# Softmax exponents scaled by ScalarE ahead of the attention product, leaky sums and maximum issued one step sooner

## The diff under test

The division by the row's sum moves from VectorE, behind the attention product, to ScalarE, ahead of the transposes: four copies per group with a scale of one value per partition. `hp` is no longer written; the exponential of ELU and the last addition read the product from PSUM. VectorE issues the leaky sum and the maximum of group `s + 2` at the end of slot `s`, where it issued those of `s + 1` at the start of it. PE takes the router's logits ahead of the transposes of `p`, and the rank matmuls ahead of the product with `w_gnn`. ScalarE's exponential of the routing gap moves to the start of the next slot, and its float16 copy of the rows to the middle of the slot. The semaphore `s_hp` goes, `s_pn` comes.

```diff
--- before.py
+++ after.py
@@ -206,7 +206,7 @@
         s_att_ps = sem("s_att_ps")
         s_rsm = sem("s_rsm")
         s_rtot = sem("s_rtot")
-        s_hp = sem("s_hp")
+        s_pn = sem("s_pn")
         s_ex = sem("s_ex")
         s_elu = sem("s_elu")
         s_x1 = sem("s_x1")
@@ -496,10 +496,13 @@
                         last = act.activation(p[:, q, b, :], p[:, q, b, :], ACT.Exp, bias=nmx[:, q, b:b + 1],
                                               accum_out=sm[:, q, b:b + 1])
                     last.then_inc(s_p, 1)
+                if routes(s - 1, (k + 3) % 4):
+                    act.wait_ge(s_gap, (s - 4) // BG + 1)
+                    act.activation(egap[:, :], gap[:, :], ACT.Exp).then_inc(s_egap, 1)
                 g, q = s, k % 2
                 if group(g):
-                    act.wait_ge(s_hp, g + 1)
-                    act.activation(ex[:, q, :, :], hp[:, q, :, :], ACT.Exp).then_inc(s_ex, 1)
+                    act.wait_ge(s_att_ps, g + 1)
+                    act.activation(ex[:, q, :, :], ps_att, ACT.Exp).then_inc(s_ex, 1)
                 g, q = s - 2, k % 2
                 if group(g):
                     act.wait_ge(s_xT_ps, g + 1)
@@ -518,6 +521,20 @@
                     if since(g, 2):
                         act.wait_ge(s_leaky, g - 1)
                     act.activation(e_sc[:, q, :, :], ps_s, ACT.Relu, scale=SLOPE - 1.0).then_inc(s_relu, 1)
+                g, q = s + 1, (k + 1) % 2
+                if group(g):
+                    act.wait_ge(s_rsm, g + 1)
+                    act.nop(nofuse=True)
+                    for b in range(GB):
+                        last = act.activation(p[:, q, b, :], p[:, q, b, :], ACT.Copy, scale=rsm[:, q, b:b + 1])
+                    last.then_inc(s_pn, 1)
+                g, q, kg = s - 2, k % 2, (k + 2) % 4
+                if group(g):
+                    act.wait_ge(s_xn, g + 1)
+                    if since(g, 4):
+                        act.wait_ge(s_scat[kg], (g - kg) * 32)
+                    hi = row_out[:, kg, :, 0:D // 2].bitcast(F16)
+                    act.copy(hi[:, :, 0:D - 1], xn[:, q, :, 0:D - 1]).then_inc(s_xn_hi, 1)
                 g, q = s + 1, (k + 1) % 2
                 if group(g):
                     act.wait_ge(s_pT_ps, g + 1)
@@ -551,16 +568,6 @@
                     if since(g, 2):
                         act.wait_ge(s_s_ps, g - 1)
                     act.copy(hT[:, q, :, :], ps_hT).then_inc(s_hT, 1)
-                if routes(s, k):
-                    act.wait_ge(s_gap, j + 1)
-                    act.activation(egap[:, :], gap[:, :], ACT.Exp).then_inc(s_egap, 1)
-                g, q, kg = s - 2, k % 2, (k + 2) % 4
-                if group(g):
-                    act.wait_ge(s_xn, g + 1)
-                    if since(g, 4):
-                        act.wait_ge(s_scat[kg], (g - kg) * 32)
-                    hi = row_out[:, kg, :, 0:D // 2].bitcast(F16)
-                    act.copy(hi[:, :, 0:D - 1], xn[:, q, :, 0:D - 1]).then_inc(s_xn_hi, 1)
             phase_a(act, slot)
             for e in range(E):
                 v = slice(e * H, (e + 1) * H)
@@ -737,33 +744,17 @@
                 v = veps[:, q1, :]
                 if roots:
                     r = Chain(dve, s_root, (s + 3) * 8, 8)
-                if group(s):
-                    dve.wait_ge(s_p, s + 1)
-                    dve.reciprocal(rsm[:, q, :], sm[:, q, :]).then_inc(s_rsm, 1)
                 if roots:
                     dve.wait_ge(s_veps, s + 4)
                 if group(s - 1):
                     dve.reciprocal(rec2[:, :], v[:, GB:2 * GB]).then_inc(s_rec2, 1)
-                if group(s + 1):
-                    dve.wait_ge(s_relu, s + 2)
-                    if since(s, 1):
-                        dve.wait_ge(s_pT_ps, s)
-                    dve.tensor_tensor(p[:, q1, :, :], ps_s, e_sc[:, q1, :, :], ALU.add).then_inc(s_leaky, 1)
                 if group(s - 1):
                     dve.wait_ge(s_rec2, s)
                     dve.tensor_scalar(v[:, 2 * GB:], rec2[:, :], -EPS, 1.0 + EPS, ALU.mult, ALU.add).then_inc(s_vqe, 1)
-                if group(s + 1):
-                    dve.wait_ge(s_leaky, s + 2)
-                    dve.tensor_reduce(nmx[:, q1, :], p[:, q1, :, :], AXX, ALU.max, negate=True).then_inc(s_nmx, 1)
                 if group(s - 1):
                     dve.wait_ge(s_vqe, s)
                 if roots:
                     r.step(dve.tensor_scalar(guess[:, :].bitcast(I32), v.bitcast(I32), -0.5, GUESS, ALU.mult, ALU.add))
-                if group(s):
-                    dve.wait_ge(s_rsm, s + 1)
-                    dve.wait_ge(s_att_ps, s + 1)
-                    dve.tensor_tensor(hp[:, q, :, :], ps_att, spread(rsm[:, q, :], [128, GB, D], 2),
-                                      ALU.mult).then_inc(s_hp, 1)
                 if roots:
                     r.wait()
                     r.step(dve.tensor_tensor(root[:, :], guess[:, :], guess[:, :], ALU.mult))
@@ -782,6 +773,9 @@
                 if group(g):
                     dve.wait_ge(s_xn_hi, g + 1)
                     dve.tensor_tensor(lo[:, :, 0:D - 1], xn[:, q1, :, 0:D - 1], hi[:, :, 0:D - 1], ALU.subtract).then_inc(s_xn_lo, 1)
+                if group(s + 1):
+                    dve.wait_ge(s_p, s + 2)
+                    dve.reciprocal(rsm[:, q1, :], sm[:, q1, :]).then_inc(s_rsm, 1)
                 if roots:
                     r.wait()
                     r.step(dve.tensor_tensor(guess[:, :], root[:, :], root[:, :], ALU.mult))
@@ -807,7 +801,7 @@
                                       ALU.mult).then_inc(s_rtot, 1)
                 if group(s):
                     dve.wait_ge(s_elu, s + 1)
-                    dve.scalar_tensor_tensor(x1[:, of(s), :], hp[:, q, :, :], 0.0, x1[:, of(s), :],
+                    dve.scalar_tensor_tensor(x1[:, of(s), :], ps_att, 0.0, x1[:, of(s), :],
                                              ALU.max, ALU.add).then_inc(s_x1, 1)
                 if group(s - 1):
                     dve.wait_ge(s_rtot, s)
@@ -815,9 +809,17 @@
                     dve.scalar_tensor_tensor(nbias[:, q1, :].rearrange("p (l b) -> p l b", l=2), mv[:, q1, :, :, 0], -1.0,
                                              rinv[:, q1, 0:2 * GB].rearrange("p (l b) -> p l b", l=2),
                                              ALU.mult, ALU.mult).then_inc(s_nbias, 1)
+                if group(s + 2):
+                    dve.wait_ge(s_relu, s + 3)
+                    if since(s, 0):
+                        dve.wait_ge(s_pT_ps, s + 1)
+                    dve.tensor_tensor(p[:, q, :, :], ps_s, e_sc[:, q, :, :], ALU.add).then_inc(s_leaky, 1)
                 if group(s) and not routes(s, k):
                     dve.wait_ge(s_x1, s + 1)
                     stats(s, q, st2, s_stats2)
+                if group(s + 2):
+                    dve.wait_ge(s_leaky, s + 3)
+                    dve.tensor_reduce(nmx[:, q, :], p[:, q, :, :], AXX, ALU.max, negate=True).then_inc(s_nmx, 1)
                 if group(s) and not routes(s, k):
                     mean_variance(s, q, st2, 1, s_stats2, s_aggr2)
                 if routes(s, k):
@@ -960,7 +962,7 @@
                 pe.wait_ge(s_w_staged, 16 * 2 * E)
                 pe.wait_ge(s_fold, 2)
                 pe.wait_ge(s_b1_l, 1)
-                for s_read in {0: (s_hT,), 1: (s_wh,), 2: (s_leaky,), 3: (s_pT,), 4: (s_hp,), 5: (s_xT,), 6: (s_l,)}.get(e, ()):
+                for s_read in {0: (s_hT,), 1: (s_wh,), 2: (s_leaky,), 3: (s_pT,), 4: (s_x1,), 5: (s_xT,), 6: (s_l,)}.get(e, ()):
                     pe.wait_ge(s_read, NG)
                 if e >= 7:
                     pe.wait_ge(s_w_lo, 2 * (e - 7) + 1)
@@ -995,12 +997,6 @@
                     for b in range(GB):
                         last = pe.matmul(ps_s[:, b, :], hT[:, q, b, :], wa1_rep[:, :], start=False, stop=b == GB - 1)
                     last.then_inc(s_s_ps, 1)
-                g, q = s + 1, (k + 1) % 2
-                if group(g):
-                    pe.wait_ge(s_p, g + 1)
-                    if since(g, 1):
-                        pe.wait_ge(s_pT, g)
-                    transposes(ps_pT, p, q).then_inc(s_pT_ps, 1)
                 g, q = s - 2, k % 2
                 if group(g):
                     pe.wait_ge(s_xT, g + 1)
@@ -1011,10 +1007,16 @@
                     last.then_inc(s_l_ps, 1)
                 g, q = s + 1, (k + 1) % 2
                 if group(g):
+                    pe.wait_ge(s_pn, g + 1)
+                    if since(g, 1):
+                        pe.wait_ge(s_pT, g)
+                    transposes(ps_pT, p, q).then_inc(s_pT_ps, 1)
+                g, q = s + 1, (k + 1) % 2
+                if group(g):
                     pe.wait_ge(s_pT, g + 1)
                     pe.wait_ge(s_wh, g + 1)
                     if since(g, 1):
-                        pe.wait_ge(s_hp, g)
+                        pe.wait_ge(s_x1, g)
                     for b in range(GB):
```

(16 more changed lines are left out.)

## The program it belongs to

```python
def layernorm(x):                                  # eps 1e-5, no scale or shift
    m = x.mean(-1, keepdims=True); v = x.var(-1, keepdims=True)
    return (x - m) / sqrt(v + eps)

# x (128, 128, 128) float32; adj (128, 128)
h = layernorm(x)
Wh = h @ W                                         # (128, 128)
e = leaky_relu((Wh @ a1)[:, :, None] + (Wh @ a2)[:, None, :], 0.2)
e = where((adj > 0) | eye, e, -inf)
x = x + elu(softmax(e) @ Wh)

t = x.reshape(16384, 128)
top_p, top_idx = top_k(softmax(t @ Wr + br), 2)    # 8 experts
weights = top_p / top_p.sum(-1, keepdims=True)
xe = layernorm(t) * ln_g[e] + ln_b[e]              # for each expert e
y = gelu(xe @ W1[e] + b1[e]) @ W2[e] + b2[e]       # W1 (128, 512), W2 (512, 128)
out = x + (weights * the two chosen y).sum()
```

## Where the time went without the edit

| | |
|---|---|
| median of 3 runs | 890.37 us (888.57 to 890.87) |
| the profiled execution | 890.82 us, its span 889.1 us |
| PE busy | 669.3 us (75%) |
| VectorE (DVE) busy | 668.7 us (75%) |
| ScalarE (ACT) busy | 553.0 us (62%) |
| GpSimd (POOL) busy | 556.0 us (63%) |
| row scatters, first start | 71.8 us |
| row scatters, last start | 421.0 us |

### Its profile

One profiled execution on the slowest core, in us unless ns is written; L12 is line 12 of the kernel. 1 busy time (PEld: TensorE's weight loads), 2 busy tenths in 40 slices (PEclk: granted clock), 3 DMA queues, 4 the chain that ended last, 5 costly groups with the idle time before them and its releaser, 6 DMA issues.

```text
span 889.1 us, 23337 instructions
## 1 busy us (share of the span) xinstructions
PE 669.3 (75%) x6594; PEld 572.5 (64%) x6595; DVE 668.7 (75%) x2419; ACT 553.0 (62%) x1043; POOL 556.0 (63%) x552
## 2 busy tenths in 40 slices
PE   3787777777777776575699999999999999992000
PEld 2566555666566655421598999999999999991000
DVE  4688988888988898956377777777777777772890
ACT  2687777777777777433476777777777777770000
POOL 1016677777677777777077777777777777776000
PEclk9887988887988799555799999999999999996555
DMA  6743111111111111113345444444444444441999
GB/s 189 209 137 109 50 50 50 50 50 50 43 54 53 50 48 55 49 53 107 53 87 96 94 93 99 96 92 96 101 97 98 100 93 96 94 87 42 421 408 283
DMA packets 172245, 92.93 MB, mean 105 GB/s; under 512 B 121208, under 2 KB 160781, under 8 KB 170144
## 3 DMA queue, kind: packets, MB, share of 16 engines
q1 hardware_dynamic: 138656, 49.81, 23.2%
q0 software_dynamic: 16896, 34.12, 12.2%
q10 hardware_dynamic: 16640, 8.39, 3.2%
HBM read 30.74 MB, written 44.73 MB: 85 GB/s over the span
## 4 chain that ended last, share of the span: by engine, by line
issue 26%; POOL 24%; DVE 15%; ACT 14%; PE 12%; DMA 4%; POOLq 1%; SPq 0%; ACTq 0%; DVEq 0%
POOL y_d L481 21%; ACT arena L534 5%; ACT arena L545 5%; PE ps L1039 4%; POOL rows_d L471 3%; PE ps L973 3%; PE ps L994 2%; DMA w2h<-y_d 2%; DVE x L810 1%; DVE st L645 1%; ACT arena L496 1%; PE ps L996 1%; DVE x L947 1%; DVE arena L751 1%; DVE x L949 1%
## 5 line engine op out<-in xcount | busy, mean ns | idle before, releaser
L481 POOL DMA_INDIRECT y_d<-w_stage,y_idx x272 | 290.5, 1068 | 106.0 <-issue 106.0
L471 POOL DMA_INDIRECT rows_d<-row_out,idx x256 | 259.6, 1014 | 113.4 <-issue 90.5
L581 ACT ACTIVATE arena<-ps 128x1024 f32<-128x1024 f32 x136 | 138.8, 1021 | 102.9 <-PE ps L1093 100.6
L1106 PE MATMUL ps<-w2h,arena 128*128 x2176 | 198.2, 220 | 3.7 <-DVE arena L921 3.7
L1106 PE MATMUL ps<-w2l,arena 128*128 x1088 | 192.3, 220 | 0.0
L1106 PEld LDWEIGHTS ps<-w2h,arena 128*128 128x128 f16 x2176 | 165.1, 98 | 11.7 <-issue 4.4
L921 DVE TENSOR_TENSOR arena<-arena 128x1024 f16<-128x1024 f32 x136 | 161.1, 1222 | 13.0 <-ACT arena L585 12.9
L1091 PE MATMUL ps<-w_stage,w1h 128*128 128x256 f16 x544 | 149.5, 275 | 18.9 <-DMA w_stage<-rows_d 17.6
L1092 PE MATMUL ps<-w_stage,w1h 128*128 128x256 f16 x544 | 149.4, 275 | 0.0
L1093 PE MATMUL ps<-w_stage,w1l 128*128 128x256 f16 x544 | 149.3, 274 | 0.0
L585 ACT CAST arena<-arena 128x1024 f16<-128x1024 f32 x136 | 142.2, 1046 | 7.9
(11 more groups left out here) (170 smaller groups left out, 1191.4 us busy)
## 6 DMA issues: line engine op xcount, KB each, us to landing
x<-in_x_dram SPq DMA_DIRECT2D x16, 512.0 KB, 3.8
out_dram<-x ACTq DMA_DIRECT2D x16, 512.0 KB, 6.2
y_d<-w_stage,y_idx POOLq DMA_INDIRECT x272
w_stage<-in_L_ffn_W_dram SPq DMA_DIRECT2D x16, 256.0 KB, 5.8
rows_d<-row_out,idx POOLq DMA_INDIRECT x256, 2.3
w1h<-y_d SPq DMA_DIRECT2D x4, 1024.0 KB, 7.5
w1l<-y_d SPq DMA_DIRECT2D x4, 1024.0 KB, 7.6
w2h<-y_d SPq DMA_DIRECT2D x4, 1024.0 KB, 7.9
```

The costliest lines, as they stand in the source:

```text
L471: pool.indirect_dma_start(rows_d[:, :], bass.IndirectOffsetOnAxis(ap=idx[:, kg, n:n + 1], axis=0), row_out[:, kg, n % GB, :], None).then_i ...
L481: pool.indirect_dma_start(y_d[:, :], bass.IndirectOffsetOnAxis(ap=y_idx[:, k, c:c + 1], axis=0), yw[:, k % YB, c, :], None, bounds_check=P ...
L581: act.activation(hid(q)[:, v, :], ps_up[:, v, :], ACT.Gelu, scale=1.0 / WS).then_inc(s_gelu, 1)
L1106: last = pe.matmul(ps_y(q)[:, n, :], part(q)[:, c, n * 128:(n + 1) * 128], w[:, v], start=c == 0 and m == 0, stop=c == HC - 1 and m == 2)
```

## Expected

The prediction took GpSimd's row scatters to bound the kernel before the expert stage, with about 9 of some 14 us of block waits won and the expert stage unchanged: 890.4 - 9 = 881 us, range 875 to 893.

## Measured

The edit cost 0.72% of the run time.

The changed kernel takes 895.75 us (median of 16 runs, 891.44 to 900.53), the kernel before 889.53 us in the same session (16 runs, 885.93 to 893.0). The ratio is 1.0072, with a 95% interval of 1.0052 to 1.0092: the change costs about 6 us. The profiled execution took 894.99 us, its span is 893.2 us, against 889.1 us before.

A forecast was written before the change was run, and what follows sets the result against it.

The forecast's parts named there:

- GpSimd paces the stage: Before the expert stage, GpSimd's 256 row scatters set the pace, busy 259.6 us from 71.8 to 422.0 us.
- only some 14 us of border waits can be won: Of GpSimd's 90.5 us issue idle, 76.8 us is constant; about 14 us is waiting for new blocks, about 9 won.
- the floor of a block: GpSimd's least time for 16 scatters, about 21.1 us (16 x (1.014 + 0.30)), against 21.9 before the change.
- the sum: The forecast's subtraction for the whole kernel: 890.4 us less 9 us of GpSimd's waiting gives 881 us.
- VectorE makes the blocks late, and relieving it helps: VectorE, busy 63.7 of 72 us, delays blocks; the change removes a 0.68 us multiply per group, 1.4 us a block.
- ScalarE has room for 1.6 us more a group: Four scaled copies of about 0.39 us raise ScalarE from 55.5 to about 66 busy of 72 us, still fitting.
- The strongest way to the other side: In routing steps PE's later product with W delays scores and ScalarE's series: block 22.9 us, about 906 us; slower 0.16.
- VectorE's lead: In routing steps, a lead that might absorb the delayed scores and ScalarE's series; otherwise a block takes 22.9 us.
- The expert stage does not change: The stage behind the row scatters was said to keep its time, adding nothing to the forecast.

## Looking back

### Why the prediction was wrong

The prediction said 881 us, within 875 to 893, faster with a chance of 0.72; the kernel takes 895.75 us, 0.72% slower than the 889.53 before. "Border waits" below are GpSimd's waits between two row scatters beyond the constant 0.30 us, nearly all of them for a new block of 16; the "fill" is the first slots of the pipeline, ahead of the first scatter.

**The main cause** of the slower time is where the four new scalings stand in ScalarE's order: behind relu and ahead of the copy of the transposed exponents. The scalings, PE's transposes and the copy then follow one another in each slot, in the ring that leads from one group's normalised rows through PE's scores and relu to the next group's. From relu's start to the copy's it was 0.49 us in a slot of the fill before and 2.50 us after, and the slot grew from 7.4 to 9.4 us. GpSimd's first scatter moved from 71.8 to 77.4 us, which the last scatter keeps (421.0 to 426.0 us). With the same instructions, the scalings only put ahead of the copy of `wh` and of relu, the kernel took 883.6 us (ratio 0.9932) and a slot of the fill 7.5 us. That isolates the order. In the steady part the scalings wait besides for the reciprocal of the row sums, which the change puts later in VectorE's slot (11.7 us over 21 groups); this was not separated.

- *GpSimd paces the stage, only some 14 us of border waits can be won, and about 9 of them are.* Right about what was there (12.85 us; the floor of a block is 21.0 us by its own product, 16 x 1.314, not 21.1). But the border waits grew to 19.45 us, and the sum had no term for the start of the first scatter, taken as fixed at 71.8 us. It moves with the length of the slots in the fill and came 5.6 us later; in the four variants that were run it lay between 68.0 and 80.6 us. Only shorter scatters, 252.5 us for 259.6, which the sum did not count on, kept the loss near 6 us.
- *VectorE makes the blocks late, and relieving it helps.* Borne out for one half. With the leaky sum and the maximum one step sooner alone the kernel took 879.7 us, ratio 0.9891, and ScalarE's wait of 37.2 us for the maximum is gone, in the changed kernel too. What taking the multiply off VectorE is worth no run isolates.
- *ScalarE has room for 1.6 us more a group, so VectorE and ScalarE take 20 to 21 us a block and GpSimd stays bound.* This is the step that failed. The room was there: ScalarE is busy 60.6 of 72 us, less than the 66 that were forecast, as one scaling takes 0.39 us as said but four in a row overlap and take 1.27. A sum of busy times gives a bound for an engine that never waits, and the scalings were put where others wait for them. A block took 22.1 us over five blocks from about 100 us on, against 22.0 before: of its two slots the one without a routing took 10.4 us instead of 9.1, the one that ends a routing 11.8 instead of 12.9. Without the scalings (the product left undivided) the kernel took 877.4 us with 2.8 us of border waits, close to the 881 us forecast for the whole change.
- *The strongest way to the other side: the rank matmuls ahead of the product with W delay the scores, and relu, scalings and copy follow in series.* The second half names the mechanism, but ties it to the routing slots and to PE's new order, and lets VectorE's lead absorb it. The series acts without routing too, in the fill. PE's new order was a help: with the old order put back the changed kernel was slower still, 904.1 us, ratio 1.0146, and its chain of waits shows the router's logits, which then stand behind the late transposes, as part of the ring. So the 906 us that this way gave was near 904.1 only by luck, and for an order that the change does not have.
- *The expert stage does not change.* Right: 467.1 us before and 466.2 us after, from the end of the last scatter to the end of the span.

The Trainium skill, "Perfetto Trace Analysis", section "Optimizing Scalar/DVE Operations", says that offloading work to ScalarE may make sense if VectorE is saturated. VectorE's busy time did fall (668.7 to 657.6 us), but no run here shows a gain from the offloading: with it the kernel took 895.8 us, or 883.6 with the scalings in front of relu, and with the division left on VectorE and the leaky sum and maximum moved alone 879.7 us.

What stays open: whether the order of the instructions or chance sets PE's clock in the fill, which was 0.66 from 20 to 30 us in the kernel before, 0.83 in the changed one, and 1.00 in one profiled execution each of the kernels with the leaky sum moved alone and with the scalings ahead of relu; what the reciprocal's later place on VectorE costs; and what the move of the division would take with the leaky sum left in its old place. The last two were not run.

### What to carry to other kernels

Work moved to an engine with spare time is cheap only if it stands in that engine's order where the engine would otherwise wait, and not in the chain that sets the length of a step; write down the ring of one pipeline step, engine by engine, and add the new instruction to it before looking at busy shares. In a software pipeline look at the fill separately: here the 2 us a slot were paid there while GpSimd had nothing to do yet. And a change with two parts may be a gain and a larger loss: here the sooner leaky sum and maximum alone take 10 us off, which the time of the whole does not show.

### What the runs showed of the hardware

The scatters on GpSimd are not all alike. Most take 0.96 us, and 21 of 256 took 1.3 us or more before the change, 6 after it. In GpSimd's and VectorE's timeline before the change many long scatters run beside a VectorE instruction with two large inputs in SBUF, here L784:

```profile
259.73 0.68 DVE L784 TENSOR_TENSOR row_out<-arena,row_out 128x508 f16<-128x508 f32 x1
259.90 1.34 POOL L471 DMA_INDIRECT rows_d<-row_out,idx  x1 [0.30 <-issue]
```

From 100 to 230 us all 10 scatters of over 1.05 us of the changed kernel overlapped its first addition to `x1`, `x<-arena,x`, and 3 of the other 86 did; over all 256 it is 21 of 26 long ones and 7 of the other 230. The changed kernel has one such instruction less in each group, since the last addition reads PSUM. The Trainium skill, "SBUF — State Buffer", section "SBUF: two separate sides", has a VectorE instruction with two SBUF inputs and a GpSimd instruction that reads SBUF contend for a shared pair of ports, which whichever starts first holds as an exclusive lock for the whole instruction. The scatter at 259.90 us, begun inside L784 and lasting 1.34 us instead of 0.96, agrees. The instruction mix is not all: the kernel without the scalings has no more such VectorE instructions than the changed one and 20 scatters of 1.3 us or more. The effect was not isolated; all scatters together differ by 7 us of busy time here (259.6 to 252.5 us).
